# Attention over user histories: banks for keys and scores in a ring of three, and the normalized attention made on ScalarE

### Which function is being tuned?

```python
# B 512 users, S 200 items, F 128 features, E = A = 64, all float32
cand = candidate @ Wi + bi                       # (B, E)
hist = history @ Wi + bi                         # (B, S, E)
hidden = relu((cand @ Wq)[:, None, :] + hist @ Wk)
scores = where(seq < length, hidden @ Wv, -1e9)
attn = softmax(scores, axis=1)
interest = einsum('bs,bse->be', attn, hist)
avg = sum(hist * mask, axis=1) / length
x = concat([interest, cand, avg], axis=1)
x = relu(bn(x @ W1 + b1)); x = relu(bn(x @ W2 + b2)); x = relu(bn(x @ W3 + b3))
return sigmoid(x @ Wo + bo)[:, 0]
```

### Which lines change?

Projections get three banks of their own. Keys and scores share a ring of three other banks: each unit's keys take two of them, a bank holding one pair position (v) of both quads, and wait until the ReLUs of the bank's last keys are done or its scores are read. `relu` goes through the banks in that order. ScalarE computes `attn` (weights times inverse sum) in a new `normalize` right behind the exponential, and GpSimd's `split` starts from it. The quads of `OTHER` are those of the superblock's first two units instead of its second and third, 26 in place of 28, their sums come one unit later, and the multiplications are assigned to the splits accordingly.

```diff
 SB_QUADS = 8
 SB_UNITS = SB_QUADS // 2
 UNIT_PAIRS = 4
-RING_BANKS = 4
+HIST_BANKS = 3
 FIRST_HALVED = 2
 SB_START = (*range(0, UNITS - SB_UNITS, SB_UNITS), UNITS - 4, UNITS - 2, UNITS)
 SUPERBLOCKS = len(SB_START) - 1
...
 SCORE_AT = SB_UNITS + KEY_LAG
 SCORED_IN = {SB_START[j] + SCORE_AT: j for j in range(LAST - 1)}
 
+RING_BANKS = 3
+
+
 def ring_order():
 
     for unit in range(UNITS):
-        yield "quad", 2 * unit
-        yield "quad", 2 * unit + 1
-        if unit in SCORED_IN:
-            yield "score", SCORED_IN[unit]
-    yield "score", LAST - 1
+        yield "keys", 2 * unit
+        yield "keys", 2 * unit + 1
+        if unit + KEY_LAG in SCORED_IN:
+            yield "score", SCORED_IN[unit + KEY_LAG]
+        if unit == UNITS - 2:
+            yield "score", LAST - 1
     yield "score", LAST
 
 
...
 COPIES = 3
 TILE_ROWS = 8
 
-OTHER = tuple(2 * (start + k) + at for start in range(0, 56, SB_UNITS) for k, at in ((1, 1), (2, 1)))
+OTHER = tuple(2 * (start + k) + at for start in range(0, 52, SB_UNITS) for k, at in ((0, 1), (1, 1)))
 COPIES_HELD = 2
-SUM_LAG = 2
+SUM_LAG = 3
 
 FREE_AT = UNITS - DELAY
 
...
         table_loader = sb("table_loader", [1, 1])
         result = sb("result", [1, 2, HALF])
 
+        hist_ps = psum("hist_ps", [128, HIST_BANKS, 512])
         ring_ps = psum("ring_ps", [128, RING_BANKS, 512])
-        key_ps = psum("key_ps", [128, 2, 512])
         attn_ps = psum("attn_ps", [128, 2, 512])
         w1 = param("w1").rearrange("p (c n) -> p c n", c=3)
 
         def ring_bank(kind, n):
             return ring_ps[:, RING_AT[kind, n] % RING_BANKS, :]
 
-        z1_banks = RING_AT["quad", QUADS - 2] % RING_BANKS
-        z1 = ring_ps[:, z1_banks:z1_banks + 2, 0:HALF]
+        z1_at = RING_AT["keys", 2 * UNITS - 2] % RING_BANKS
+        z1 = ring_ps[:, z1_at:z1_at + 2, 0:HALF]
         z2, z3, z4 = (bank.rearrange("p (h n) -> p h n", h=2)
-                      for bank in (ring_bank("score", LAST - 1)[0:HID2], ring_bank("score", LAST - 1)[0:HID3],
-                                   ring_bank("score", LAST)[0:1]))
+                      for bank in (hist_ps[0:HID2, 2, :], hist_ps[0:HID3, 2, :], ring_bank("score", LAST)[0:1, :]))
 
         def superblock(unit):
             j = sum(start <= unit for start in SB_START) - 1
...
             return 2 * (g - others_before(g))
 
         def attn_banks(unit):
-            return key_ps if unit > FREE_AT and (unit - FREE_AT) % 2 == 1 else attn_ps
-
-
-        def key_banks(unit):
-            return ring_ps[:, z1_banks:z1_banks + 2, :] if unit == UNITS - 1 else key_ps
+            return hist_ps if unit > FREE_AT and (unit - FREE_AT) % 2 == 1 else attn_ps
 
         warmup_cleared = sem("warmup_cleared")
         early_landed = sem("early_landed")
...
 
             def split(j):
                 bank = j % 2
-                done = 4 * j
+                done = 3 * j
                 pool.wait_ge(inv_ready, j + 1)
                 wait(pool, parts_ready, j)
-                pool.tensor_scalar(attn[:, :], weights[:, bank, :], inv_sum[:, bank:bank + 1], 1.0,
-                                   ALU.mult, ALU.mult).then_inc(split_steps, 1)
                 pool.tensor_scalar(part_a[:, :], weights[:, bank, :], inv_sum[:, bank:bank + 1], param("keep1"),
                                    ALU.mult, ALU.mult).then_inc(split_steps, 1)
+                pool.wait_ge(attn_made, j + 1)
+                pool.wait_ge(split_steps, done + 1)
+                pool.tensor_tensor(rest[:, :], attn[:, :], part_a[:, :], ALU.subtract).then_inc(split_steps, 1)
                 pool.wait_ge(split_steps, done + 2)
-                pool.tensor_tensor(rest[:, :], attn[:, :], part_a[:, :], ALU.subtract).then_inc(split_steps, 1)
-                pool.wait_ge(split_steps, done + 3)
                 pool.tensor_scalar(part_b[:, :], rest[:, :], param("keep2"), 1.0,
                                    ALU.mult, ALU.mult).then_inc(split_steps, 1)
-                pool.wait_ge(split_steps, done + 4)
+                pool.wait_ge(split_steps, done + 3)
 
                 if j >= 2:
                     pool.wait_ge(attn_spread, SB_START[j - 1])
...
                 if j == 1:
                     constants()
                 for n, g in enumerate(OTHER):
-                    if SB_START[j] <= g // 2 < SB_START[j + 1]:
+                    if SB_START[j] - 1 <= g // 2 < SB_START[j + 1] - 1:
                         multiply(n)
 
         @block.scalar
...
                 act.wait_ge(key_ready, unit + 1)
 
                 wait(act, scored, unit // SB_UNITS - 1)
-                banks = key_banks(unit)
-                for at in range(2):
-                    g = 2 * unit + at
-                    for v in range(2):
-                        act.activation(hidden[:, g % HID_SLOTS, v, :], banks[:, v, at * SEQ:(at + 1) * SEQ], ACT.Relu,
-                                       bias=query[:, 2 * g + v:2 * g + v + 1]).then_inc(relu_done, 1)
+                for v in range(2):
+                    for at in range(2):
+                        g = 2 * unit + at
+                        act.activation(hidden[:, g % HID_SLOTS, v, :], ring_bank("keys", 2 * unit + v)[:, at * SEQ:(at + 1) * SEQ],
+                                       ACT.Relu, bias=query[:, 2 * g + v:2 * g + v + 1]).then_inc(relu_done, 1)
 
             def copy_spread(n):
                 act.wait_ge(attn_spread, OTHER[n] // 2 + 1)
...
                 wait(act, parts_ready, j - 1)
                 act.activation(weights[:, bank, :], scores[:, bank, :], ACT.Exp, bias=neg_max[:, bank:bank + 1], scale=-1.0,
                                accum_out=weight_sum[:, bank:bank + 1]).then_inc(exp_done, 1)
+
+            def normalize(j):
+                bank = j % 2
+                act.wait_ge(inv_ready, j + 1)
+
+                wait(act, split_steps, 3 * (j - 1) + 2)
+                act.activation(attn[:, :], weights[:, bank, :], ACT.Copy,
+                               scale=inv_sum[:, bank:bank + 1]).then_inc(attn_made, 1)
 
             def mlp_stage(n, stage):
                 pairs = MLP_PARTS[n]
...
             act.wait_ge(bias_ready, 1)
             act.activation(query[:, :], attn_ps[:, 0, 0:HALF], ACT.Identity, bias=query_bias[:, 0:1]).then_inc(query_ready, 1)
             act.wait_ge(cand_product, 1)
-            act.activation(cand[:, :], key_ps[:, 0, 0:HALF], ACT.Identity, bias=param("bi")).then_inc(cand_ready, 1)
+            act.activation(cand[:, :], ring_ps[:, 0, 0:HALF], ACT.Identity, bias=param("bi")).then_inc(cand_ready, 1)
             act.wait_ge(query_ready, 1)
             for unit in range(UNITS):
                 if unit + 1 in SCORED_IN:
                     exponent(SCORED_IN[unit + 1])
+                    normalize(SCORED_IN[unit + 1])
                 relu(unit)
                 for n, g in enumerate(OTHER):
                     if g // 2 == unit + KEY_LAG - DELAY:
...
                         product_sum(n)
                 if unit == UNITS - 2:
                     exponent(LAST - 1)
+                    normalize(LAST - 1)
 
             exponent(LAST)
+            normalize(LAST)
             act.activation(table_loader[:, :], param("bo", slice(0, 1)), ACT.Sigmoid)
             mlp_stage(0, 1)
             mlp_stage(0, 2)
...
         @block.tensor
         def _(pe):
             def keep_busy():
-                pe.matmul(key_ps[:, 1, 0:QCOLS], warmup[:, 0:128], warmup[:, :], start=True, stop=True)
+                pe.matmul(ring_ps[:, 1, 0:QCOLS], warmup[:, 0:128], warmup[:, :], start=True, stop=True)
 
             def queries():
                 for name in ("wk2", "wq2"):
...
                                             start=True, stop=True)
                 product.then_inc(query_product, 1)
                 for h in range(2):
-                    product = pe.matmul(key_ps[64 * h:64 * h + 64, 0, 0:HALF], param("wi"),
+                    product = pe.matmul(ring_ps[64 * h:64 * h + 64, 0, 0:HALF], param("wi"),
                                         candT[:, h, :, :].rearrange("f g v -> f (g v)"), start=True, stop=True)
                 product.then_inc(cand_product, 1)
 
             def whole_project(g):
                 pe.wait_ge((first_quad_landed, batch_landed[0])[g], 16)
                 for h in range(2):
-                    product = pe.matmul(ring_bank("quad", g)[64 * h:64 * h + 64, 0:QCOLS], param("wi"),
+                    product = pe.matmul(hist_ps[64 * h:64 * h + 64, g, 0:QCOLS], param("wi"),
                                         history[:, 0, h, 2 * g:2 * g + 2, :].rearrange("f p s -> f (p s)"),
                                         start=True, stop=True)
                 product.then_inc(hist_ready, 1)
-
-            def wait_bank(kind, n):
-                at = RING_AT[kind, n] - RING_BANKS
-                if at >= 0:
-                    before, m = RING[at]
-                    if before == "quad":
```

(35 more changed lines are left out.)

### Where does the old version spend its time?

One profiled execution on the slowest core, in us unless ns is written; L12 is line 12 of the kernel. 1 busy time (PEld: TensorE's weight loads), 2 busy tenths in 40 slices (PEclk: granted clock), 3 DMA queues, 4 the chain that ended last, 5 costly groups with the idle time before them and its releaser, 6 DMA issues.

```text
span 208.3 us, 7517 instructions
## 1 busy us (share of the span) xinstructions
PE 198.2 (95%) x2628; PEld 92.7 (44%) x2628; DVE 162.1 (78%) x971; ACT 136.5 (66%) x444; POOL 97.8 (47%) x152
## 2 busy tenths in 40 slices
PE   7899999999999999999999999999999999996864
PEld 3334445445444544454544545454545454342430
DVE  1458569797969797888979796978789797979950
ACT  2225566676778586767767776858687776778533
POOL 7900062685444463636264444536362636445800
PEclk9999999999999999999999999999999999999995
DMA  6999999797969898897979697879879792000000
GB/s 190 394 425 416 413 412 363 262 322 249 347 222 331 276 310 305 269 333 258 308 259 332 239 343 242 292 300 317 317 262 327 232 334 117 5 3 2 0 3 2
DMA packets 10231, 53.80 MB, mean 258 GB/s; under 512 B 1105, under 2 KB 2001, under 8 KB 10194
## 3 DMA queue, kind: packets, MB, share of 16 engines
q1 hardware_dynamic: 9906, 52.95, 71.7%
q10 hardware_dynamic: 288, 0.37, 0.6%
HBM read 53.32 MB, written 0.00 MB: 256 GB/s over the span
## 4 chain that ended last, share of the span: by engine, by line
PE 84%; DVE 4%; DMA 4%; issue 2%; ACT 2%; POOL 1%; SPq 1%; DVEq 0%; ACTq 0%; POOLq 0%
PE ring_ps L493 41%; PE key_ps L521 23%; PE ring_ps L534 11%; PE attn_ps L554 6%; DMA history<-history_dram 4%; DVE scratch L680 2%; DVE kept L665 1%; PE ring_ps L593 1%; PE ring_ps L567 1%; PE ring_ps L585 1%; ACT hidden L371 1%; ACT x L401 1%; PE ring_ps L579 1%; ACT result L413 0%; SPq L251 0%
## 5 line engine op out<-in xcount | busy, mean ns | idle before, releaser
L665 DVE SCALAR_TENSOR_TENSOR kept<-item,lens,ring_ps 128x200 f32<-128x200 f32 x256 | 95.6, 420 | 28.5 <-PE ring_ps L493 19.1
L493 PE MATMUL ring_ps<-history,params 64*64 64x400 f32 x1008 | 113.7, 503 | 0.2
L371 ACT ACTIVATE hidden<-key_ps,query 128x200 f32<-128x200 f32 x252 | 87.2, 429 | 39.3 <-PE key_ps L521 39.3
L680 DVE CUSTOM_DVE_ANT_0 scratch<-attn_ps,kept 128x200 f32<-128x200 f32 x184 | 57.2, 362 | 1.6 <-PE attn_ps L554 1.6
L521 PE MATMUL key_ps<-kept,params 64*64 64x400 f32 x504 | 56.3, 512 | 0.3 <-DVE kept L665 0.2
L323 POOL TENSOR_TENSOR product_sb<-spread_copy,kept 128x400 f32<-128x400 f32 x28 | 29.0, 1036 | 55.9 <-ACT spread_copy L377 55.9
L493 PEld LDWEIGHTS ring_ps<-history,params 64*64 64x64 f32 x1008 | 41.5, 132 | 28.7 <-issue 25.7
L521 PEld LDWEIGHTS key_ps<-kept,params 64*64 64x64 f32 x504 | 16.2, 131 | 34.8 <-DVE kept L665 28.9
L534 PE MATMUL ring_ps<-hidden,wv_rows 128*32 128x200 f32 x512 | 25.3, 336 | 1.5 <-ACT hidden L371 1.5
L554 PEld LDWEIGHTS attn_ps<-parts,spread 64*64 64x64 bf16 x480 | 14.3, 106 | 26.8 <-issue 10.9
L302 POOL TENSOR_SCALAR attn<-weights,inv_sum 128x200 f32<-128x200 f32 x17 | 7.4, 433 | 36.3 <-DVE inv_sum L695 36.3
(11 more groups left out here) (73 smaller groups left out, 86.7 us busy)
## 6 DMA issues: line engine op xcount, KB each, us to landing
history<-history_dram SPq DMA_DIRECT2D x63, 800.0 KB, 5.2
history<-history_dram SPq DMA_DIRECT2D x2, 400.0 KB, 4.9
candT<-candidates_dram SPq DMA_DIRECT2D x1, 256.0 KB, 5.7
params<-parameters_dram SPq DMA_DIRECT2D x1, 248.5 KB, 12.3
params<-parameters_dram ACTq DMA_DIRECT2D x1, 226.5 KB, 2.5
lens_raw<-lengths_dram ACTq DMA_DIRECT2D x1, 136.5 KB, 3.9
probability<-result SPq DMA_DIRECT2D x1, 2.0 KB
```

The source lines that it names most:

```text
L371: act.activation(hidden[:, g % HID_SLOTS, v, :], banks[:, v, at * SEQ:(at + 1) * SEQ], ACT.Relu, bias=query[:, 2 * g + v:2 * g + v + 1]).t ...
L493: product = pe.matmul(ring_bank("quad", g)[64 * h:64 * h + 64, 0:QCOLS], param("wi", rows), history[rows, unit % LOAD_SLOTS, h, 2 * at:2 * ...
L665: dve.scalar_tensor_tensor(out=kept[:, g % KEPT_SLOTS, u, :], in0=item[:, :], scalar=pair_len[:, col:col + 1], in1=ring_bank("quad", g)[:, ...
L680: dve.tensor_tensor_reduce(scratch[:, at, v, :], banks[:, at, v * SEQ:(v + 1) * SEQ], kept[:, q % KEPT_SLOTS, v, :], 1.0, 0.0, ALU.mult, A ...
```

### How fast was the old version?

| what | us |
|---|---|
| median of three | 209.96 (209.46 to 210.76) |
| the profiled execution, its own time | 210.29 |
| its span in the profile | 208.3 |
| TensorE busy | 198.2 (95%) |
| VectorE busy | 162.1 (78%) |
| ScalarE busy | 136.5 (66%) |
| GpSimd busy | 97.8 (47%) |

### Faster or slower?

Run time went up by 0.53%.

| | before | after |
|---|---|---|
| median of 20 executions | 210.23 us (209.01 to 211.76) | 211.52 us (209.58 to 212.56) |
| the profiled execution, its own time | 210.29 | 210.32 |
| its span | 208.3 | 208.3 |

The ratio is 1.0053, interval 1.0029 to 1.0078: a little slower, where 2.4% faster was forecast.

The account below looks back on a forecast made before the run. TensorE was taken to bound the body. Gains of 6 us from 15 groups and about 0.5 from the first units, against 1.1 lost at the end, gave 209.96 - 6.5 + 1.1 = 204.6, stated as 205 us, range 201 to 209.5.

Parts of the forecast that it names:

- What bounds the kernel: Body: TensorE bounds it, losing short waits inside each group of four units, with keys 0.93 us behind their projection.
- How much there was to remove: Each group: about three key-bank waits of 0.24 us and one of 0.2 for GpSimd's parts, up to 0.9 us together.
- That VectorE holds the middle projection: Inside a group: the masked sum of three quads ago sets that projection's start, at about its old time.
- leaves 0.4 us a group: TensorE's gain in the group's two later units stays: 0.4 us a group, 6 us over 15 groups.
- the strongest way to the other side: Groups: late masked sums stall TensorE and ScalarE's stop delays keys, 0.4 us lost each, ending at 213 us; slower over 1%: 0.08.
- That the normalizing on ScalarE does the groups little harm: Groups: ScalarE waits for the inverse, then takes the 0.43 us step, but its next ReLU still comes nearly in time.
- The first units: Start of the kernel: the first units, which have no attended sums, gain about 0.5 us more.
- Fewer quads off VectorE near the end: Near the end: four attended sums more on VectorE cost 0.5 us.
- The last ReLUs: End: the last unit's ReLUs stand behind the inverse and 0.43 us of normalizing, making the last scores 1.0 us later.
- GpSimd's shorter split: End: the shorter split returns 0.4 us of the 1.0 us by which the last scores come later.

### Why was the prediction wrong?

**The main cause.** A group of four units is the stretch from one projection right behind a score to the next such projection; these starts are called marks, and there are 15. The change took TensorE's waits for the key banks away and put a wait for VectorE in their place, because projections had three banks instead of four; and it put a new stop of ScalarE into the end. Each has a run that shows it. With four attended sums of VectorE in every group made over 8 of 200 items, the changed kernel's group fell from 11.21 to 10.81 us and the time from 211.52 to 205.60 us (4.0 of the 5.1 us between the profiled executions lie ahead of the 14th mark); the same shortening left the old kernel's group at 11.32 us. With the normalized attention of the last two superblocks back on GpSimd, the changed kernel took 209.07 us.

**What bounds the kernel: right.** TensorE does; the matmuls of keys waited for the last ReLUs of the keys before, and with the new banks they follow their projection after 0.75 us instead of 0.93.

**How much there was to remove: too much.** Forecast were three such waits of 0.24 us a group and 0.2 for GpSimd's parts, 0.9 in all. The old kernel's group has two: the four steps from projection to keys take 0.72, 0.93, 0.71 and 0.95 us where 0.67 is the free pace. With the wait for the parts (0.22) that is 0.76 us. The forecast also counted 15 groups, where 14 lie between the marks. And the change brought a small wait that it did not have: the second spread of a group starts 2.17 us after the mark instead of 2.07, behind the end of an attended sum; no run took that apart.

**That VectorE holds the middle projection: right; that it does so at its old time and leaves 0.4 us a group: wrong.** This is the step that failed. The measured gain is 0.10 us a group (11.31 to 11.21). The old kernel started that projection 4.95 us after the group's mark, waiting for the sum of four quads ago; the sum of three quads ago ended about then, and a projection starts 0.15 us after the end of the sum it needs. So it moved to 5.09 us, 0.14 later, though the spread ahead of it was ready earlier (4.48 us after the mark instead of 4.75); and the rest of the group had one wait of 0.28 us to give, and gave 0.24. The forecast set the sum's end (98.30) against the projection's start (98.25), took that for "about its old time", left out the 0.15 us between the end and the start, and put the rest of the group at 0.4 us. Put alone into the old kernel, with nothing else changed, the wait for three quads ago cost 0.20 us a group and 4.4 us in all (214.19 against 209.74 us). The changed kernel, with the same wait, has a group of 11.21 us instead of 11.51: the rest of the change gave 0.30, and the lost bank took 0.20 of it back. The forecast named the lost bank as the strongest way to the other side, 0.4 us a group slower with ScalarE's stop in it, and gave any slowing of over 1% a chance of 0.08; the lost bank cost 0.20 us a group, less than the 0.30 that the rest gave, and ScalarE's stop in the groups cost nothing.

**That the normalizing on ScalarE does the groups little harm: right, and it does them no good either.** With that step on GpSimd the group is 11.21 us as well. The 0.43 us it takes off GpSimd's chain lay under VectorE's wait.

**The first units: right in sign.** 0.5 us was forecast for them. The first mark came 0.16 us earlier and the first group was 10.81 us instead of 11.32, 0.67 in all; one stop of 1.2 us behind VectorE's masked sum, ahead of the first mark, stands against it.

**Fewer quads off VectorE near the end: right.** Forecast 0.5 us; the group before the end grew from 11.55 to 12.26 us, while the usual one shrank. With 28 quads it was 11.69. But the lost bank has a hand in it: in the old kernel, with its 28 quads, the wait for three quads ago alone made this group 12.32 us. And with 28 quads the changed kernel's time, 211.12 us, was not measurably better.

**The last ReLUs: right in size, wrong in what followed.** 1.0 us was forecast and 1.0 measured (8.29 against 9.28 us from the 15th mark to the last scores, without and with the normalizing there). GpSimd's shorter split was to return 0.4. It did so for the scores before the last (4.70 us from the 15th mark to those scores, 5.05 before the change and 5.06 with all the normalizing back on GpSimd); the last split returned nothing, since at the end the chain does not run through the split: TensorE's queue holds the second layer of the network ahead of the last spread, that waits for a ReLU of ScalarE, and this for the table load, which the second normalizing pushed back. The chain of waits of the changed kernel has exactly that:

```profile
194.49 0.46 ACT attn L399
194.97 0.89 ACT L448
...
196.47 0.63 ACT x L407
197.10 0.04 issue
197.14 0.99 PE hist_ps L590 x2
```

The first ReLU of the network starts 4.04 us after the last scores (196.38 less 192.34), in the old kernel 3.56: that is the 0.5 us lost behind the last scores.

The load takes 1.28 us here. The Trainium skill's page "ScalarE: Activation LUTs", section "What ACT_TABLE_LOAD costs", has about 1283 ns for the load itself, and the trace agrees. The same page of the Trainium skill adds about 1380 ns of draining, and there the trace differs: the load starts 0.02 us after the normalizing's end, and the next activation 1.30 us after the load's start.

**What was missing altogether: the clock.** The profiled executions have equal spans, yet the medians differ by 1.3 us. Of the changed kernel's 20 executions, 12 have a mean granted clock of 0.980 or less and a median of 211.61 us; the other 8 have 0.981 to 0.993 and a median of 210.58. None of the old kernel's executions whose clock is on record, 38 of them, was under 0.983, and none of 20 with the last two normalizings, or all, back on GpSimd under 0.984. A profiled execution of the low kind (0.977, a kernel that differs only in two more quads taken off VectorE) shows half clock (1.2 GHz) from about 192.7 us (mean 0.92 from 191 to 193 us, then 0.50): TensorE had stood still for 2.4 us and begun the last scores 0.5 us before. So the longer stop there seems to cost twice: 1.0 us each time, and in more than half of the executions about another 1.0. The Trainium skill's page "TensorE: Matmul & The Clock Gate", section "What's actually happening", says that a throttled clock is the default and activity releases it. The trace agrees: the half clock came behind the idle stretch, and the full clock was back at about 196 us, with TensorE busy throughout 193 to 197 us. That the clock makes the rest of the medians' difference is inferred from means and one profile; no run held the clock alone.

**The sum.** In the profiled executions: 1.9 us gained up to the 14th mark, 0.7 lost in the group before the end, 0.7 up to the last scores (1.0 for the ReLUs less 0.35 from the shorter split ahead of the scores before), 0.5 behind them; nothing is left. In the medians another 1.3 us are lost, most likely to the clock.

### What carries over to other kernels?

When buffers are redistributed, write down for each ring how far back its wait reaches, and set that against the end of the release plus the step from release to start, not against the release alone: here two times 0.05 us apart made a stop that moved a projection by 0.14 to 0.20 us in every group, and it hid most of what the other edits gave. A ring's slack is set by where the releasing work stands in its engine's order; VectorE made four attended sums ahead of the masked sum that TensorE needed, and shortening those took 0.4 us off every group of the changed kernel. An operation moved to an engine with idle time holds up what stands behind it when it must wait for a third engine: in the groups that cost nothing, since TensorE waited for VectorE, but at the end, where the last ReLUs and a table load stand behind it, it cost 1.0 and 0.5 us.

### What did the runs show that was not expected?

With an idle stretch of TensorE of 2.4 us, where 1.4 to 1.5 us had stood, the mean granted clock came out low (0.975 to 0.980) in 12 of 20 executions of one kernel and not in the other 8. Of two profiled executions with that stretch, of kernels that differ in two quads, one shows the half clock behind it and one does not, and they are 1.1 us apart from the 15th mark to the end. And an attended sum of VectorE over 8 items is a row of 0.16 us where one over 200 has 0.36, but the next one starts after 0.09 us instead of 0.29: by pace, the short sums cost a third, and by the length of their rows nearly half.
